# Awaiting every PNA chain step and splitting the attention product in a four-layer graph network kernel

**Profiler page.** The page is one execution under the profiler, slowest core; times in us unless marked ns, Lnnn a source line. Parts: engine busy times, 40 slices in busy tenths (PEclk is TensorE's granted clock), DMA queues, the critical chain, the costliest instruction groups (busy, mean ns, idle before and its releaser), DMA issues.

```text
span 8451.3 us, 183343 instructions
## 1 busy us (share of the span) xinstructions
PE 2957.8 (35%) x68209; PEld 2625.1 (31%) x68209; DVE 5582.7 (66%) x19895; ACT 1078.4 (13%) x2576; POOL 5787.9 (68%) x5711
## 2 busy tenths in 40 slices
PE   3766366555566556654655540000010000100000
PEld 3766355544555445553555430000000000000000
DVE  6777588776778677876877757667556676433332
ACT  0000022222222212222222210000000000000000
POOL 4677577763777557773777637777667777377776
PEclk9988788777878778886887775555555555555555
DMA  2233244442444334442444412222222222212221
GB/s 96 72 79 80 59 144 166 167 157 64 169 161 159 123 106 159 168 159 78 150 159 168 157 61 69 61 69 69 54 82 61 69 68 62 63 49 52 52 52 46
DMA packets 299213, 853.22 MB, mean 101 GB/s; under 512 B 121431, under 2 KB 122408, under 8 KB 269528
## 3 DMA queue, kind: packets, MB, share of 16 engines
q1 hardware_dynamic: 93976, 593.04, 18.0%
q0 software_dynamic: 184096, 199.72, 12.6%
q10 hardware_dynamic: 21024, 59.38, 2.1%
HBM read 289.31 MB, written 562.03 MB: 101 GB/s over the span
## 4 chain that ended last, share of the span: by engine, by line
POOL 63%; issue 22%; DVE 6%; DMA 4%; PE 3%; ACT 0%; DVEq 0%; SPq 0%; POOLq 0%; ACTq 0%
POOL gath L485 33%; POOL qsel L485 15%; POOL XT L485 14%; PE psO L761 1%; POOL nodes L485 1%; DMA gath<-rgcn_table,reli 1%; DVE msgs L1251 1%; DVE Z L960 1%; DMA rgat_table<-tab 1%; DVE fa L1012 1%; PE psT L754 1%; DVE msgs L960 1%; DMA runs<-rows 0%; PE psO L641 0%; PE psO L763 0%
## 5 line engine op out<-in xcount | busy, mean ns | idle before, releaser
L485 POOL DMA_INDIRECT gath<-rgat_table,reli x1568 | 1583.7, 1010 | 498.8 <-issue 498.8
L485 POOL DMA_INDIRECT qsel<-pna_table,srci x1232 | 1346.3, 1093 | 724.4 <-issue 373.6
L1389 DVE SCALAR_TENSOR_TENSOR rows<-rows,negs_now,msgs 128x128 f32<-128x128 f32 x3136 | 1073.7, 342 | 662.8 <-ACT msgs L880 570.5
L676 PE MATMUL psH<-Z,qx 128*128 128x64 bf16 (+1 forms) x23100 | 1476.3, 202 | 74.4 <-DVE qx L1042 16.7
L485 POOL DMA_INDIRECT XT<-pna_table,srci x1232 | 1190.8, 967 | 375.4 <-issue 368.1
L676 PEld LDWEIGHTS psH<-Z,qx 128*128 128x128 bf16 x23100 | 1334.4, 104 | 188.6 <-DVE qx L1042 186.1
L676 PE MATMUL psH<-QN,qx 128*128 128x64 bf16 x10080 | 1133.7, 203 | 0.0
L1393 DVE SCALAR_TENSOR_TENSOR rows<-rows,cont_now,msgs 128x128 f32<-128x128 f32 x3136 | 1069.4, 341 | 0.0
L676 PE MATMUL psH<-Z,tab 128*128 128x64 bf16 (+1 forms) x15400 | 978.8, 199 | 88.7 <-DVE tab L1042 50.1
L676 PEld LDWEIGHTS psH<-QN,qx 128*128 128x128 bf16 x10080 | 981.6, 105 | 0.0
L485 POOL DMA_INDIRECT gath<-rgcn_table,reli x784 | 758.5, 967 | 318.7 <-issue 241.5
(11 more groups left out here) (319 smaller groups left out, 6890.5 us busy)
## 6 DMA issues: line engine op xcount, KB each, us to landing
runs<-rows SPq DMA_DIRECT2D x224, 1792.0 KB
runs<-rows SPq DMA_DIRECT2D x56, 1008.0 KB
gath<-in_pna_near ACTq DMA_DIRECT2D x116, 384.0 KB
runs<-rows SPq DMA_DIRECT2D x28, 924.0 KB
qx<-rgat_spread SPq DMA_DIRECT2D x56, 448.0 KB, 5.5
gath<-rgat_table,reli POOLq DMA_INDIRECT x1568, 2.5
runs<-rows SPq DMA_DIRECT2D x56, 448.0 KB
qsel<-pna_table,srci POOLq DMA_INDIRECT x1232
```

Of the source, the lines that this page charges most:

```text
L485: pool.indirect_dma_start(dst, None, table, bass.IndirectOffsetOnAxis(ap=idx, axis=0), **({} if bound is None else dict(bounds_check=bound ...
L676: last = nc.tensor.matmul(psH[:, c * w:(c + 1) * w], hots[s % RING][:, c * P:(c + 1) * P], part[:, s, :], start=False, stop=False)
L1389: st.add(V.scalar_tensor_tensor(rv[:, h, j, 0:2 * F], before[:, 0:2 * F], negs_now[:, h * n + j:h * n + j + 1], mv[:, h, j, 0:2 * F], ALU. ...
```

**Old kernel.**

| what | before |
|---|---|
| median of 3 runs (range) | 8472.98 us (8470.67 to 8485.88) |
| profiled execution, its time / its span | 8453.01 us / 8451.3 us |
| busy: GpSimd (POOL), VectorE (DVE), TensorE (PE), ScalarE (ACT) | 68%, 66%, 35%, 13% |
| share of the chain that ended last: POOL, issue, DVE, DMA, PE | 63%, 22%, 6%, 4%, 3% |
| PNA gathers, h = 0 (qsel) | x1232, mean 1093 ns |
| PNA gathers, h = 1 (XT) | x1232, mean 967 ns |
| GAT gathers / RGAT gathers | x588, mean 1036 ns / x1568, mean 1010 ns |
| POOL's idle time before the GAT gathers | 264.6 us, of it 45.7 us until DVE's L1128, the line that gives the gather buffer back |
| DVE's idle time before the first operation of the PNA chain steps (L1389) | 662.8 us, of it 570.5 us until ACT's messages |

**Computes.**

```
# attention (GAT, RGAT): softmax over the edges of a destination
agg = segment_sum(attn[:, :, None] * out_j, dst)
# PNA: four running quantities over the edges of a destination
msg = concat([h[src], h[dst]], 1) @ WM + bM
s, mean_sq = segment_sum(msg, dst), segment_sum(msg * msg, dst) / denom
mx, mn = segment_max(msg, dst), segment_min(msg, dst)
```

**Change tried.** A PNA chain step is now always followed by a wait for VectorE's own last operation. Before, that wait stood only where no one-hot tile followed, and a one-hot tile was issued right behind the second operation of the step. In both attention layers the product of the gathered rows and their weights, one operation over 28 edge columns, becomes four operations of seven columns each, and each is awaited (tt is a tensor_tensor with a wait behind it).

```diff
+WEIGH = 7
...
-                    tt(m4[:, :, :, 0:a.D], gath[:, h, :, 0:F].rearrange("p j (k d) -> p j k d", k=a.H),
-                       bc(m4[:, :, :, a.D:], [P, n, a.H, a.D]), ALU.mult)
+                    for j in range(0, n, WEIGH):
+                        few = slice(j, j + WEIGH)
+                        tt(m4[:, few, :, 0:a.D], gath[:, h, few, 0:F].rearrange("p j (k d) -> p j k d", k=a.H),
+                           bc(m4[:, few, :, a.D:], [P, WEIGH, a.H, a.D]), ALU.mult)
                     dve.sem_inc(rows_free, 1)
...
                             st.add(V.scalar_tensor_tensor(rv[:, h, j, 2 * F:], before[:, 2 * F:],
                                                           cont_now[:, h * n + j:h * n + j + 1], mv[:, h, j, F:], ALU.mult, ALU.add))
-                            if not one_hots or s == T:
-                                st.wait()
+                            st.wait()
                             for _ in range((2 if j < 5 and not h else 1) if one_hots and s < T else 0):
                                 one_hot(ring, near, b + 1, s)
                                 s += 1
```

**After the run.** Change in run time: -1.7%.

The changed kernel took 8324.83 us (8316.29 to 8327.92) against 8471.83 us before (8455.61 to 8485.88) on the same chip: a ratio of 0.9826, 95% interval 0.9806 to 0.9845, so 1.7% faster. The profiled execution took 8316.29 us with a span of 8314.5 us.

What follows compares the result with a forecast made beforehand. The prediction took GpSimd's gathers, held up by VectorE's one-hot tiles and attention product, to bound PNA and RGAT. It summed 8473 - 110 (PNA) - 45 (RGAT) + 10 (GAT) = 8328 us, predicting 8330 us, range 8250 to 8430.

Steps and rivals of the forecast that it cites:

- Gathers on GpSimd set the end, and VectorE's operations hold them up.: PNA and RGAT: the chain that ended last is nearly all GpSimd gathers, held up by one-hot tile and product.
- In PNA only the one-hot tiles stand in the way.: PNA: gathers take 1.29 us where one-hot tiles follow unawaited steps, 0.94 us beside awaited steps; 110 us to save.
- The waits cost 2.2 us a pair and fit into VectorE's idle time.: PNA: the added wait costs 0.11 us a step, 2.2 us over 20 steps, inside about 5 us idle a pair.
- A piece still stalls a gather by 0.3 us, so that RGAT saves 0.8 us a block.: RGAT: pieces of roughly 0.63 us stall about 1.7 gathers by 0.3 us each; 0.8 us saved in 56 blocks, 45 us.
- GAT pays up to 17 us, as GpSimd waits there for the product's end.: GAT: GpSimd partly waits for the product's end; 0.6 us later in 28 blocks costs up to 17 us, taken as 10.

**Why the prediction was right in its total and wrong in its parts.**

The main cause of the gain is the attention product in four pieces: GpSimd's gathers, which set the end of both attention layers, no longer stand behind a 2.02 us operation of VectorE. The pieces alone measured 0.9883 and 0.9880 of the kernel before, about 100 of the 147 us. The waits in PNA are worth little: beside the pieces they gave 47 us on one chip (8278.08 against 8324.98 us), and without the pieces, on another chip, they made the kernel 0.3% slower (ratio 1.0027). Whether the chip or the missing pieces makes that difference was not tested. The forecast, 8330 us, met the measured 8324.83 us by luck, because three wrong terms cancelled: 110, 45 and -10 us were forecast for PNA, RGAT and GAT, and the first pair of profiles shows 28, 83 and 19.

- *Gathers on GpSimd set the end, and VectorE's operations hold them up.* Right. With the product whole an RGAT gather took 1010 ns on average, with the pieces 956 ns, and 54 ns times 1568 gathers are 85 us, the 83 us by which RGAT became shorter. RGAT's time repeats well: 2296 to 2299 us in three profiles with the whole product, 2214 to 2217 us in six with awaited pieces. The Trainium skill says in "SBUF — State Buffer", section "Who interferes with whom", that GpSimd and VectorE take turns on shared access and that the issue order decides which of them waits. The trace agrees: in the kernel before, gathers that began together with a one-hot tile stood behind it (1.29 us instead of 0.94), and in the changed kernel all 508 tiles of over 0.5 us began 0.5 to 0.7 us behind the start of a gather.

- *In PNA only the one-hot tiles stand in the way.* Wrong. It was argued from gathers of 0.94 us beside chain steps that were awaited. Without the waits behind the last chain steps of a pair, where no tile follows, the kernel before became 240 us slower (ratio 1.0295), and its PNA gathers took 219 us more, as much as PNA itself did. A gather took 2.06 us there, and one 2.32 us in the changed kernel without those waits; both ended 0.8 us behind the last chain operation of the stretch. So these two came through only when VectorE stood still; others slipped through such a stretch in 0.98 us, and why is open. The Trainium skill says on the same page, in "SBUF: two separate sides", that whichever of the two starts first has the access for the whole instruction; here a gather stood through several scalar_tensor_tensor operations of 0.34 us each, which start before the one ahead has ended, so one instruction's length is no bound on the delay.

- *The waits cost 2.2 us a pair and fit into VectorE's idle time.* This is the step that failed for PNA. The wait's price, 0.11 us, was taken from a step followed by another chain operation; in front of a tile, which also has a wait of its own for TensorE, the distance from the chain operation became 0.47 instead of 0.27 us (that the second wait makes it dearer was not tested). That is 0.20 us in 20 steps, 4 us a pair, and the idle time was about 5 us. VectorE was left with 107 us of idle time until ScalarE's messages, of 570 before, and it became PNA's limit: 2 us more of VectorE's work in each pair came through in full (226 us over 112 pairs), and 82 us of that idle time still stood, so the rest was not to be had. So PNA saved 28 us in the first pair of profiles, where 110 were forecast, although the gathers became shorter than the forecast needed (1093 to 974 ns, 1.3 us a pair against 1.0). Even the 28 us are hardly clear of the spread: four profiles with the PNA of before show 3979 to 4005 us.

- *A piece still stalls a gather by 0.3 us, so that RGAT saves 0.8 us a block.* Wrong by a factor of about two in the gain, which was 1.5 us a block: in the traced block gathers among the awaited pieces took 0.94 and 0.98 us, and RGAT saved 83 us, not 45. With the same pieces issued back to back gathers of 1.30 us come back and RGAT saves 58 us. So both count: that the operation is cut, and that VectorE pauses between the cuts.

- *GAT pays up to 17 us, as GpSimd waits there for the product's end.* Wrong. The 45.7 us of waiting, which the forecast took for a wait in every block, were a single wait at the start of the stage. Who waited for whom, GpSimd in GAT, kernel before and changed kernel (us in total, times, longest us):

```profile
POOL gath L485 <- DVEq L1128: 45.7, 1, 45.7
...
POOL gath L486 <- DVEq L1131: 45.8, 1, 45.8
```

  GAT saved 18.7 us as RGAT did: its 588 gathers fell from 1036 to 995 ns, 24 us in all.

Left open: why the one-hot tiles, and with them PNA, take different times in kernels with the same PNA code (1066.9 to 1142.3 us of tiles, 3932.1 to 4002.9 us of PNA). The traces show what differs: 303, 508 and 630 of the 2800 tiles took over 0.5 us, and every one of them began 0.5 to 0.7 us behind the start of a gather. Once VectorE sets the pace, each tile that a gather holds up lengthens PNA; how often a tile falls into that stretch was not controlled in any run. The 6.9 us less in RGCN belong to no part of the change: with the waits alone, too, the last stage took 1179.2 us, against 1185.7 in the first profile.

**What to carry to other kernels.**

Where GpSimd issues the DMAs that set the pace, look at what VectorE does in the same moment: cut its long operations and let it pause, and the gathers shorten, at a cost that VectorE must have idle time for. Before adding waits on an engine, price them at the very instruction that follows, add them over the loop and hold the sum against that engine's idle time, since relief for one engine can make the other the limit. And read a total of waiting time together with its count: one wait of 45.7 us is not 28 of 1.6 us.

**What the runs showed of the hardware that was not expected.**

- A stretch of scalar_tensor_tensor operations without pauses, 0.26 us apart, can hold up an indirect DMA of GpSimd until its end: gathers of 2.06 and 2.32 us ended 0.83 and 0.82 us behind it, and so did one of 3.90 us, while another gather in such a stretch took 0.98 us. What lets one through was not found.
- It goes the other way too: in the PNA of the changed kernel a one-hot tile took over 0.5 us instead of 0.36 only if it began 0.5 to 0.7 us behind the start of a gather (744 of the 2800 tiles began there, and 508 of them were long).
- Four back-to-back tensor_tensor operations of 128 x 448 held gathers up less than one of 128 x 1792 (973 against 1010 ns on average), and with a wait behind each, which adds 0.38 us to a block's product (2.22 to 2.60 us), hardly at all (958 ns).
- Removing waits that nothing needs for its data made the kernel before 2.95% slower.
